# Cross-attention's output projection in three fp32r passes

## The chip, the cores and the metric

The kernel runs on one core of a Trainium2 chip. The metric is the device time of one execution in microseconds (us); the profile adds one execution with every instruction of every engine. Its engines are PE (TensorE, matmuls; PEld are its weight loads), DVE (VectorE), ACT (ScalarE), POOL (GpSimd) and SP (SyncE, which here only issues transfers).

## The reference

One Perceiver block over 32 sequences of 64 rows and 256 columns, in fp32:

```python
x = x + xattn(layernorm(x), ctx_512, ...)   # cross-attention: 16 heads of 16, causal
x = x + attn(layernorm(x), ...)             # self-attention: 16 query heads of 128, 4 key heads
x = x + ffn(layernorm(x), ...)              # RMS norm, quantised gated MLP
# in xattn, after softmax and the product with v:
out = out.transpose(0, 2, 1, 3).reshape(b, sq, H)   # 64 x 256 for each sequence
return out @ Wout.T                                 # 256 x 256
```

The change touches the last line, the output projection of cross-attention.

## The kernel before

The 2048 rows are 16 tiles of 128 rows; four tiles make a chunk (`CT` = 4, `CHUNKS` = 4). Cross-attention is phase 1 (to about 120 us), self-attention phase 2, the MLP phase 3. Each engine has its program written out by hand in program order; semaphores order the engines against one another, and a wait holds everything behind it on its engine.

In phase 1 the four engines walk over the tiles `n = c*CT + j` together. For a tile TensorE makes the scores (L1394, L1401), VectorE takes the maximum (L925) and subtracts it (L927), ScalarE does the exponential (L658), TensorE transposes the probabilities (L391), ScalarE copies them out of PSUM (L645), TensorE multiplies by v (`attend`, L1311), and VectorE divides by the row sum (`normalise_o`, L884 and L886). The end of a tile lags by two: while tile `j` has its scores made, tile `j - 2` is transposed (`transpose_o`, L391), copied out by ScalarE into `xoT` (`evacuate_oT`, L649), multiplied by the output weights on TensorE (`project`, L1333) and added to the residual by VectorE (`add_cross`, L893). `project` is a plain fp32 product: for each of two 128-row halves one matmul of `xoT` against 256 columns of `xwout`, and each of them stands in the trace as two records.

Other products are made in three passes over fp32r pairs: a value is split into a high part (the cast to fp32r) and a low part (the value less the high part), and `three_passes` (L1243 to L1247) adds high x high, low x high and high x low. The rows `hT` are split by ScalarE (L633, high) and VectorE (L876, `low_half`), and `q_front` then projects the queries of the next chunk from them. The weights of self-attention come in 20 pieces of 128x512 (`att_pieces`), which SyncE loads into a stage of two buffers (`load_piece`, L409) and GpSimd splits (`split`, L493 and L495): twelve pieces of the query, key and value weights, then eight of `wo_hi` and `wo_lo`. A piece is loaded only when GpSimd has used the one two before it. Between its pieces GpSimd also raises the variances of a chunk to the power -1/2 (`inv_root`, L485), which VectorE's `normalise` (L866) waits for; GpSimd's next piece in turn waits for those normalised rows (`p1_hn`).

SyncE's queue holds, in this order for each chunk, some pieces, sixteen small transfers that spread the keys into block-diagonal form (`spread_k`, L426), the context of a later chunk (L415), and, in between, rows of x. The two transfers of the output weights (L450) come early, at the end of the start-up loads. TensorE waits for all 20 pieces in phase 2 at the fourth pair of heads (`first and i == 3` in `phase_2`, ahead of the scores L1612); GpSimd goes on behind the pieces with a sum over partitions and with the quantisation of the MLP weights.

Of the kernel before, what the change touches and what calls it, by code (L numbers as in the profile page):

```python
# [37 lines left out]
P = 128  # L38
# [39 lines left out]
def build(nc, x, ctxT, x_wqT, x_wkT, x_wvT, x_woutT, a_wq, a_wk, a_wv, a_wo, f_norm, f_wgvT, f_woutT,  # L78
          c_ident, c_causal, c_cosq, c_cosk, out):
    es = ExitStack()  # L80
    with es:
# [46 lines left out]
        with ExitStack() as p1:  # L128
            def sb1(name, shape, dt=F32):
                return p1.enter_context(nc.sbuf_tensor(name, shape, dt))  # L130

            xwq_hi = sb1("xwq_hi", [P, KD, D], F32R)
            xwq_lo = sb1("xwq_lo", [P, KD, D], F32R)
            xwk = sb1("xwk", [P, D])
            xwv = sb1("xwv", [P, D])
            ctx_c = sb1("ctx_c", [P, 2, CR])

            kbd = sb1("kbd", [P, 2, CB, KD, HQ, SQ])
            kraw = sb1("kraw", [P, CB, KD, SQ])
            own = sb1("own", [P, HQ])  # L140
            xwout = sb1("xwout", [P, KD, D])
            vbd = sb1("vbd", [P, CB, OCT, 2, XV])
            on_sb = sb1("on_sb", [P, 2, D])
            xoT = sb1("xoT", [P, KD, P])
            pT_sb = sb1("pT_sb", [P, 2, 1024])

        with ExitStack() as p2:
# [31 lines left out]
        s_const = sem("constants_loaded")  # L179
        s_wv = sem("cross_wv_loaded")  # L180
        s_wout = sem("cross_wout_loaded")
        s_ctx = [sem(f"context_loaded{i}") for i in range(2)]
        s_x0 = sem("x_first_half_loaded")
        s_piece = [sem(f"piece_loaded{i}") for i in range(2)]
# [50 lines left out]
        p1_rc = sem("p1_sum_inverted")  # L235
        p1_on = sem("p1_o_normalised")
        p1_oT = sem("p1_o_transposed")
        p1_oe = sem("p1_oT_in_sbuf")
        p1_y = sem("p1_y_projected")
        p1_x = sem("p1_residual_updated")  # L240
# [53 lines left out]
        xwq_raw = pT_sb[:, 0, 0:KD * D].rearrange("p (k n) -> p k n", k=KD)  # L294
        s2_sb = sc_sb[:, 0, CR:2 * CR]
        pT2_hi, pT2_lo = (t[:, :, :].rearrange("p g (t n) -> p g t n", t=CT) for t in (pT_hi, pT_lo))
        u_sb = sc_sb[:, 0, 0:2 * D].rearrange("p (i d) -> p i d", i=2)
        ur_sb = stage[:, 0, :].rearrange("p (i d) -> p i d", i=2)
        ln_sb = stage[:, 1, :].rearrange("p (i d) -> p i d", i=2)
# [4 lines left out]
        def f32(ap):  # L304
            return ap.bitcast(F32)
# [90 lines left out]
        @block.sync  # L396
        def _(sp):
            def load_x(c):
                sp.dma_start(xres[:, c * CT:(c + 1) * CT, :],
                             x_d[:, c * CT:(c + 1) * CT, :]).then_inc(s_x[c], 16)  # L400

            def load_piece(i):

                if i >= 2:
                    sp.wait_ge(s_pieceused, i - 1)
                dst, src = stage[:, i % 2, :], (att_pieces + mlp_pieces)[i][0]
                if len(src.shape) == 3:
                    dst = dst.rearrange("p (k n) -> p k n", k=src.shape[1])
                sp.dma_start(dst, src).then_inc(s_piece[i % 2], 16)  # L409

            def load_ctx(c):
                if c >= 2:
                    sp.wait_ge(p1_v, c - 1)
                for r in range(2):
                    sp.dma_start(ctx_c[r * L:(r + 1) * L, c % 2, :], ctxT[:, c * CR:(c + 1) * CR]).then_inc(s_ctx[c % 2], 16)  # L415

            def spread_k(c):

                sp.wait_ge(p1_ke, c + 1)
                if c == 1:  # L420
                    sp.wait_ge(s_kzero, 1)
                for half in range(2):
                    bs = slice(half * CB // 2, (half + 1) * CB // 2)
                    for h in range(OCT):
                        rows = slice(h * XD, (h + 1) * XD)
                        sp.dma_start(kbd[rows, c % 2, bs, :, h % HQ, :], kraw[rows, bs, :, :]).then_inc(p1_kbd[half], 16)  # L426

            def load_slices(c):
                if c >= 1:
                    sp.wait_ge(s_abs, c * 2)  # L430
                for w, flat in zip(w_slices, (gv_flat, fo_flat)):
                    n = w.shape[1]
                    sp.dma_start(w, flat[:, c * n:(c + 1) * n]).then_inc(s_fpiece, 16)

            sp.dma_start(xres[:, 0:2, :], x_d[:, 0:2, :]).then_inc(s_x0, 16)
            sp.dma_start(xwq_raw, k_on_p(x_wqT)).then_inc(s_wq, 16)
            sp.dma_start(xres[:, 2:CT, :], x_d[:, 2:CT, :]).then_inc(s_x[0], 16)
            sp.wait_ge(s_ident, 16)
            for dst, src in ((causal, c_causal), (cosq, c_cosq), (cosk, c_cosk)):
                sp.dma_start(dst[:, :], src).then_inc(s_const, 16)  # L440
            for h in range(2):
                for m in range(KD):
                    sp.dma_start(xwv[h * L:(h + 1) * L, :].rearrange("p (r m c) -> p m r c", r=2, m=KD)[:, m, :, :],
                                 x_wvT[:, m * P:(m + 1) * P].rearrange("l (r c) -> l r c", r=2)).then_inc(s_wv, 16)
            load_x(1)
            load_ctx(1)
            load_piece(0)
            load_piece(1)
            for m in range(KD):
                sp.dma_start(xwout[m * SQ:(m + 1) * SQ, :, :],  # L450
                             x_woutT.rearrange("(m r c) n -> m c r n", r=2, m=KD)[m]).then_inc(s_wout, 16)
            load_x(2)
            for c in range(1, CHUNKS):
                for i in range(max(2, CHUNK_PIECES * c - 6), CHUNK_PIECES * c - 1):
                    load_piece(i)
                spread_k(c)
                if c < CHUNKS - 1:
                    load_ctx(c + 1)
                if c == 1:
                    load_x(3)  # L460
            load_slices(0)
            for i in range((CHUNKS - 1) * CHUNK_PIECES - 1, N_ATT):
                load_piece(i)
            for c in range(1, CHUNKS):
                load_slices(c)
            for i in range(N_ATT, N_ATT + N_MLP):
                load_piece(i)
            sp.wait_ge(p1_x, TILES)
            sp.dma_start(norm_w[:, :], f_norm.to_broadcast([P, D])).then_inc(s_norm, 16)
            for it in range(TILES):  # L470
                sp.wait_ge(p3_y, it + 1)
                sp.dma_start(out_d[:, bass.ds(it, 1), :], xres[:, bass.ds(it, 1), :]).then_inc(s_out, 16)
            sp.wait_ge(s_out, 16 * TILES)
# [3 lines left out]
        def _(pool):  # L477
# [20 lines left out]
            for half, (ready, done) in enumerate(((s_mv0, s_rstd0), (s_mv, s_rstd))):  # L498
                pool.wait_ge(ready, 1)
                two = slice(2 * half, 2 * half + 2)  # L500
                nc.gpsimd.tensor_tensor(rstd[:, 0, two], veps[:, 0, two], power[:, 0:2], ALU.pow).then_inc(done, 1)
            for c in range(CHUNKS):
                for i in range(CHUNK_PIECES):
                    if i == 1 and c + 1 == CHUNKS:
                        pool.wait_ge(p2_hn, CT)
                    split(c * CHUNK_PIECES + i)
                    if i == (1 if c == 0 else 0) and c + 1 < CHUNKS:
                        inv_root(0, c + 1, max(2 * c, 1) + 1)
                        pool.wait_ge(p1_hn, (c + 2) * CT)
                    if i == 3 and c == 1:  # L510
                        inv_root(1, 0, 4)

# [80 lines left out]
        def _(act):  # L593
# [52 lines left out]

            def evacuate_oT(c, o):
                act.wait_ge(p1_oT, c * CT + o + 1)
                nc.scalar.copy(xoT[:, :, :], psum[:, 7, D:2 * D]).then_inc(p1_oe, 1)  # L649

            def phase_1(c, more):
                for j in range(CT):
# [182 lines left out]
        def _(dve):  # L835
# [44 lines left out]
            def normalise_o(c, o):  # L880
# [6 lines left out]
                                        pv[:, :, 0:XD], per_head(small[:, 2 + i, :], XD),  # L887
                                        ALU.mult).then_inc(p1_on, 1)

            def add_cross(c, o):  # L890
                n = c * CT + o
                dve.wait_ge(p1_y, n + 1)
# [24 lines left out]
            def phase_1(c, more):  # L917

                first = not has(c, -1)
                for j in range(CT):  # L920
# [2 lines left out]
                    ps = bank(0, 2).rearrange("p (h k) -> p h k", h=XH)  # L923
                    dve.wait_ge(p1_s, n + 1)
                    nc.vector.tensor_reduce(small[:, i, :], ps, AX.X, ALU.max).then_inc(p1_mx, 1)  # L925
                    dve.wait_ge(p1_mx, n + 1)
                    nc.vector.tensor_tensor(s, ps, per_head(small[:, i, :], SQ),  # L927
                                            ALU.subtract).then_inc(p1_sh, 1)
# [71 lines left out]
            for it in range(1, CHUNKS - 1):  # L1000
                phase_1(it, True)
            phase_1(CHUNKS - 1, False)
            evacuate_q(0, 0)
            normalise_o(CHUNKS - 1, CT - 1)
            add_cross(CHUNKS - 1, CT - 2)
            evacuate_q(0, 1)


            def o_low(c, g, s, e):
# [232 lines left out]
        def _(pe):  # L1242
# [85 lines left out]
            def project(c, o):  # L1328
                pe.wait_ge(p1_oe, c * CT + o + 1)
                if c == 0 and o == 0:  # L1330
                    pe.wait_ge(s_wout, 16 * KD)
                for k in range(KD):
                    last = nc.tensor.matmul(psum[:, 7, 0:D], xoT[:, k, :], xwout[:, k, :],  # L1333
                                            start=k == 0, stop=k == KD - 1)
                last.then_inc(p1_y, 1)


# [404 lines left out]
```

## Time and profile before

| | |
|---|---|
| median of 3 runs | 487.9 us (487.8 to 488.16) |
| profiled execution, its own time | 489.19 us |
| its span, first to last instruction | 487.4 us |
| PE busy | 469.6 us, 96% of the span |
| DVE / ACT / POOL busy | 387.4 / 209.7 / 198.5 us |
| granted TensorE clock | 0.999 of full speed |
| 29.00 to 50.70: PE, DVE, POOL busy | 21.59, 16.23, 6.04 of 21.70 us |
| 50.70 to 82.30: PE, DVE, POOL busy | 30.45, 24.60, 15.94 of 31.60 us |
| 82.30 to 119.80: PE, DVE, POOL busy | 36.63, 23.59, 12.43 of 37.50 us |

Matmuls overlap in the array, so the busy time of PE counts a record until its modelled end; the step from one start to the next tells the pace. The chain that ended last is followed back from the last instruction to whatever released each one; an instruction that isn't on it can move a little without moving the end.

### The profile page before, as it was taken

What the parts mean: (1) busy time and instruction counts of PE and PEld (TensorE: products, weight loads), DVE (VectorE), ACT (ScalarE), POOL (GpSimd) and SP (SyncE); (2) the same over time, 40 slices, a digit from 0 to 9 for tenths busy, and PEclk for the clock granted to TensorE, in tenths of its full rate; (3) what the DMA queues carried; (4) which work ended last, traced back from release to release, by engine and by line L of the source; (5) the groups of instructions that cost most, each with busy time, mean ns of one, the idle gap of its engine ahead of it and who ended that gap; (6) DMA issues with size and microseconds to landing.
All of it is one profiled execution on the core that took longest, in us unless ns stands there. A gap on an engine that the chain in (4) does not pass through costs nothing.

```text
span 487.4 us, 11066 instructions
## 1 busy us (share of the span) xinstructions
PE 469.6 (96%) x4631; PEld 382.5 (78%) x4640; DVE 387.4 (79%) x792; ACT 209.7 (43%) x316; POOL 198.5 (41%) x190
## 2 busy tenths in 40 slices
PE   8799999999999999999999999999999999998994
PEld 3576766777788888888898888888888988775563
DVE  4777787675888887878988678899677798899994
ACT  3666555551662231222232333234143323568884
POOL 4333426170001299999640400041400014527895
PEclk9999999999999999999999999999999999999999
DMA  4734333520330011111000000000000000000111
GB/s 118 198 58 140 69 85 87 133 88 1 119 121 1 3 43 45 44 44 55 1 1 2 1 1 1 1 1 1 2 1 1 1 1 1 0 2 33 34 44 66
DMA packets 21345, 20.14 MB, mean 41 GB/s; under 512 B 9136, under 2 KB 17200, under 8 KB 21296
## 3 DMA queue, kind: packets, MB, share of 16 engines
q1 hardware_dynamic: 20832, 18.98, 13.4%
q8 instruction: 37, 0.61, 0.5%
q10 hardware_dynamic: 464, 0.46, 0.4%
q14 instruction: 12, 0.10, 0.1%
HBM read 15.76 MB, written 2.10 MB: 37 GB/s over the span
## 4 chain that ended last, share of the span: by engine, by line
PE 81%; POOL 5%; issue 3%; DVE 3%; SPq 2%; ACT 2%; DMA 2%; ACTq 0%; POOLq 0%; DVEq 0%
PE psum L1245 10%; PE psum L1247 9%; PE psum L1246 9%; PE psum L1507 7%; PE psum L1612 7%; PE psum L1509 6%; PE psum L1511 6%; PE psum L1494 6%; PE psum L391 6%; PE psum L1532 3%; PE psum L1311 2%; PE psum L1333 2%; SPq L426 2%; PE psum L1401 2%; PE psum L1577 2%
## 5 line engine op out<-in xcount | busy, mean ns | idle before, releaser
L1507 PE MATMUL psum<-wo_hi,oT_hi 128*128 128x256 f32 x256 | 77.6, 303 | 0.0
L710 ACT CAST oT_hi<-psum 128x512 fp32r<-128x512 f32 x64 | 34.4, 589 | 95.4 <-PE psum L1494 95.4
L1511 PE MATMUL psum<-wo_hi,oT_lo 128*128 128x256 f32 x256 | 72.0, 281 | 0.0
L1509 PE MATMUL psum<-wo_lo,oT_hi 128*128 128x256 f32 x256 | 72.0, 281 | 0.0
L485 POOL TENSOR_TENSOR rstd<-veps,power 128x4 f32<-128x4 f32 (+1 forms) x11 | 13.8, 1256 | 101.0 <-DVE mv L861 94.1
L814 ACT CAST pT_hi<-psum 128x512 fp32r<-128x512 f32 x32 | 18.8, 588 | 79.3 <-PE psum L391 79.3
L1507 PEld LDWEIGHTS psum<-wo_hi,oT_hi 128*128 128x128 f32 x256 | 48.1, 188 | 4.6
L1245 PE MATMUL psum<-hT_hi,wq_hi 128*128 128x512 f32 x128 | 51.3, 401 | 0.3 <-DVE kT L907 0.3
L913 DVE TENSOR_TENSOR qT_sb<-psum,cosq 128x512 f32<-128x512 f32 x64 | 43.7, 683 | 8.8 <-PE psum L1247 8.6
L1246 PE MATMUL psum<-hT_hi,wq_lo 128*128 128x512 f32 x128 | 50.1, 391 | 0.0
L1247 PE MATMUL psum<-hT_lo,wq_hi 128*128 128x512 f32 x128 | 50.0, 391 | 0.0
L1509 PEld LDWEIGHTS psum<-wo_lo,oT_hi 128*128 128x128 f32 x256 | 48.5, 189 | 0.6
L1511 PEld LDWEIGHTS psum<-wo_hi,oT_lo 128*128 128x128 f32 x256 | 48.1, 188 | 0.0
L1011 DVE TENSOR_TENSOR oT_lo<-psum,oT_hi 128x512 fp32r<-128x512 f32 x64 | 43.4, 682 | 2.4 <-ACT oT_hi L710 1.0
L1612 PE MATMUL psum<-kT,qT_sb 128*64 128x64 f32 x1024 | 36.9, 225 | 0.6 <-DVE qT_sb L913 0.6
L551 POOL TENSOR_TENSOR sc_sb<-sc_sb,norm_w 128x256 f32<-128x256 f32 x16 | 12.3, 771 | 60.5 <-DVE sc_sb L1058 60.5
L1612 PEld LDWEIGHTS psum<-kT,qT_sb 128*64 128x64 f32 x1024 | 32.4, 138 | 5.4 <-issue 1.2
L391 PE MATMUL psum<-ident,sc_sb 128*128 128x128 f32 x256 | 35.8, 273 | 0.5 <-ACT sc_sb L658 0.3
L391 PEld LDWEIGHTS psum<-ident,sc_sb 128*128 128x128 f32 x256 | 30.2, 140 | 5.6 <-DVE sc_sb L1163 0.8
L1144 DVE TENSOR_REDUCE small<-psum 128x8 f32<-128x512 f32 x32 | 22.0, 687 | 14.1 <-PE psum L1612 13.9
L1532 PE MATMUL psum<-wgv,uT_sb 128*128 128x512 bf16 x119 | 30.0, 379 | 0.9 <-DVE hid L1081 0.3
L527 POOL TENSOR_SCALAR stage<-stage,winv 128x512 f32<-128x512 f32 x12 | 24.2, 2016 | 13.2 <-DVE winv L1037 13.2
(159 smaller groups left out, 1139.4 us busy)
## 6 DMA issues: line engine op xcount, KB each, us to landing
stage<-a_wq SPq DMA_DIRECT2D x8, 256.0 KB, 3.3
stage<-a_wo SPq DMA_DIRECT2D x8, 256.0 KB, 2.6
wgv<-f_wgvT SPq DMA_DIRECT2D x4, 512.0 KB, 3.7
stage<-f_wgvT SPq DMA_DIRECT2D x8, 256.0 KB, 2.6
out<-xres SPq DMA_DIRECT2D x16, 128.0 KB, 1.7
xres<-x SPq DMA_DIRECT2D x3, 512.0 KB, 4.6
kbd<-kraw SPq DMA_DIRECT2D x48, 32.0 KB, 2.2
wdown<-f_woutT SPq DMA_DIRECT2D x4, 256.0 KB, 4.1
```

The source lines that it names most:

```text
L391: return nc.tensor.matmul(dst, src, idn, start=True, stop=True, is_transpose=True)
L710: nc.scalar.copy(o_rows(oT_hi, s, e), bank(4 + e).rearrange("p (t h q) -> p t h q", t=2, h=GH)).then_inc(p2_oh, 1)
L913: nc.vector.tensor_tensor(qT2[:, h % 2, :, :], bank(h % 2).rearrange("p (b k) -> p b k", b=CB), per_batch(cosq), ALU.mult).then_inc(p2_qe, 1)
L1011: nc.vector.tensor_tensor(o_rows(oT_lo, s, e), bank(4 + e).rearrange("p (t h q) -> p t h q", t=2, h=GH), f32(o_rows(oT_hi, s, e)), ALU.sub ...
L1245: nc.tensor.matmul(dst, w_hi, m_hi, start=k == 0, stop=False)
L1246: nc.tensor.matmul(dst, w_lo, m_hi, start=False, stop=False)
L1247: return nc.tensor.matmul(dst, w_hi, m_lo, start=False, stop=k == nk - 1)
L1507: nc.tensor.matmul(y, oT_hi[:, s, h, cs], wo_hi[:, a, :], start=a == 0 and t % 2 == 0, stop=False, skip_group_check=True)
L1509: nc.tensor.matmul(y, oT_hi[:, s, h, cs], wo_lo[:, a, :], start=False, stop=False, skip_group_check=True)
L1511: last = nc.tensor.matmul(y, oT_lo[:, s, h, cs], wo_hi[:, a, :], start=False, stop=a == AH - 1, skip_group_check=True)
L1532: last = nc.tensor.matmul(bank(banks + h), uT_sb[:, t % SLOTS, k * P:(k + 1) * P], wgv[:, k, c0 + h * HALF:c0 + (h + 1) * HALF], start=k = ...
L1612: last = nc.tensor.matmul(psum[e * SQ:(e + 1) * SQ, 3, b * SQ:(b + 1) * SQ], qT2[:, e, b, :], kT[:, i // 2, b * SQ:(b + 1) * SQ], start=Tr ...
```

## The change

The projection becomes three passes. The output weights are loaded into a free part of the MLP's weight tile (`xwout_raw`), and GpSimd splits them into `xwout_hi` and `xwout_lo` with a pair of instructions like that of a piece (`split_wout`), placed behind its wait for the second chunk's normalised rows. ScalarE's copy of the transposed output becomes the cast to `xoT_hi`. VectorE makes the low part (`oT_low`) for tile `j - 2` between the maximum and the subtraction of tile `j`; the last two stand among the first steps of self-attention. TensorE's `project` waits for that low part and issues six fp32r matmuls. The low parts lie in columns of `wo_lo` that belong to the last two weight pieces, so GpSimd waits for all 16 projections before it splits piece 18.

```diff
-            xwout = sb1("xwout", [P, KD, D])
+            xwout_hi = sb1("xwout_hi", [P, KD, D], F32R)
-            xoT = sb1("xoT", [P, KD, P])
+            xoT_hi = sb1("xoT_hi", [P, KD, P], F32R)
+        xwout_raw = wgv[:, 1, :].bitcast(F32)[:, 0:KD * D].rearrange("p (k n) -> p k n", k=KD)
+        xwout_lo = wo_lo[:, AH - KD:AH, :]
+        xoT_lo = wo_lo[:, AH - KD - 1, :].rearrange("p (k q) -> p k q", k=KD)
...
-                sp.dma_start(xwout[m * SQ:(m + 1) * SQ, :, :],
+                sp.dma_start(xwout_raw[m * SQ:(m + 1) * SQ, :, :],
...
+            def split_wout():
+                pool.wait_ge(s_wout, 16 * KD)
+                nc.gpsimd.tensor_scalar(xwout_hi[:, :, :], xwout_raw, 1.0, 0.0, ALU.mult,
+                                        ALU.add).then_inc(s_wosplit, 1)
+                pool.wait_ge(s_wosplit, 1)
+                nc.gpsimd.tensor_tensor(xwout_lo, xwout_raw, f32(xwout_hi[:, :, :]),
+                                        ALU.subtract).then_inc(s_wosplit, 1)
...
+                    if c * CHUNK_PIECES + i == N_ATT - 2:
+                        pool.wait_ge(p1_y, TILES)
                     split(c * CHUNK_PIECES + i)
                     if i == (1 if c == 0 else 0) and c + 1 < CHUNKS:
                         inv_root(0, c + 1, max(2 * c, 1) + 1)
                         pool.wait_ge(p1_hn, (c + 2) * CT)
+                        if c == 0:
+                            split_wout()
...
-                nc.scalar.copy(xoT[:, :, :], psum[:, 7, D:2 * D]).then_inc(p1_oe, 1)
+                nc.scalar.copy(xoT_hi[:, :, :], psum[:, 7, D:2 * D]).then_inc(p1_oh, 1)
...
+            def oT_low(c, o):
+                dve.wait_ge(p1_oh, c * CT + o + 1)
+                nc.vector.tensor_tensor(xoT_lo, psum[:, 7, D:2 * D].rearrange("p (k q) -> p k q", k=KD),
+                                        f32(xoT_hi[:, :, :]), ALU.subtract).then_inc(p1_oe, 1)
...
                     nc.vector.tensor_reduce(small[:, i, :], ps, AX.X, ALU.max).then_inc(p1_mx, 1)
+                    if has(c, j - 2):
+                        oT_low(c, j - 2)
                     dve.wait_ge(p1_mx, n + 1)
...
             phase_1(CHUNKS - 1, False)
+            oT_low(CHUNKS - 1, CT - 2)
             evacuate_q(0, 0)
             normalise_o(CHUNKS - 1, CT - 1)
             add_cross(CHUNKS - 1, CT - 2)
             evacuate_q(0, 1)
+            oT_low(CHUNKS - 1, CT - 1)
...
                 if c == 0 and o == 0:
-                    pe.wait_ge(s_wout, 16 * KD)
+                    pe.wait_ge(s_wosplit, 2)
                 for k in range(KD):
-                    last = nc.tensor.matmul(psum[:, 7, 0:D], xoT[:, k, :], xwout[:, k, :],
-                                            start=k == 0, stop=k == KD - 1)
+                    last = three_passes(psum[:, 7, 0:D], xoT_hi[:, k, :], xoT_lo[:, k, :],
+                                        xwout_hi[:, k, :], xwout_lo[:, k, :], k)
```

## Rows read from the trace of the kernel before

**Rows 1.** The chain that ended last: start us, us, what.

```profile
29.01 1.06 PE psum L1333 x4
...
50.75 0.63 POOL wq_hi L493
...
65.55 4.70 DMA stage<-a_wk
...
75.24 1.38 DVE hn L866 x4
76.62 1.14 DVE small L925
77.78 1.24 DVE sc_sb L927
...
82.31 0.50 PE psum L1245
...
140.43 1.08 PE psum L1612 x32
```

**Rows 2.** Line L1333: duration ns min/median/max, first and last start us.

```profile
L1333 PEld LDWEIGHTS psum<-xwout,xoT x64: 186/190/190, 28.9 to 119.2; 128*128 128x128 f32 x64
L1333 PE MATMUL psum<-xwout,xoT x64: 379/379/483, 28.9 to 119.4; 128*128 128x256 f32 x64
```

**Rows 3.** Timeline of PE around one projection: start us, us to the last end, what.

```profile
92.09 1.13 PE L1333 MATMUL psum<-xwout,xoT 128*128 128x256 f32 x4
93.15 0.41 PE L1394 MATMUL psum<-causal_bf,ident_bf 64*64 64x512 bf16 x4
```

**Rows 4.** Timeline of PE: self-attention's output projection, first, second and last of twelve.

```profile
142.38 0.39 PE L1507 MATMUL psum<-wo_hi,oT_hi 128*128 128x256 f32 x1
142.60 0.28 PE L1509 MATMUL psum<-wo_lo,oT_hi 128*128 128x256 f32 x1
...
143.81 0.28 PE L1511 MATMUL psum<-wo_hi,oT_lo 128*128 128x256 f32 x1
```

**Rows 5.** Timeline of all engines, 26 to 50 us, with the idle time before.

```profile
26.48 0.62 POOL L493 TENSOR_SCALAR wq_hi<-stage 128x512 fp32r<-128x512 f32 x1 [1.94 <-DVE hn L866]
...
28.42 0.62 POOL L493 TENSOR_SCALAR wq_hi<-stage 128x512 fp32r<-128x512 f32 x1
...
30.80 1.22 DVE L876 TENSOR_TENSOR hT_lo<-psum,hT_hi 128x1024 fp32r<-128x1024 f32 x1 [0.27 <-ACT hT_hi L633]
...
31.68 0.37 ACT L649 COPY xoT<-psum 128x256 f32<-128x256 f32 x1 [0.91 <-PE psum L391]
31.94 1.21 DVE L925 TENSOR_REDUCE small<-psum 128x16 f32<-128x1024 f32 x1
...
32.27 0.48 PE L1245 MATMUL psum<-hT_hi,xwq_hi 128*128 128x512 f32 x1
...
33.19 1.23 DVE L927 TENSOR_TENSOR sc_sb<-psum,small 128x1024 f32<-128x1024 f32 x1
...
43.83 0.62 POOL L493 TENSOR_SCALAR wq_hi<-stage 128x512 fp32r<-128x512 f32 x1 [13.43 <-DMA stage<-a_wq]
...
47.69 1.02 POOL L485 TENSOR_TENSOR rstd<-veps,power 128x4 f32<-128x4 f32 x1
...
48.95 0.42 DVE L893 TENSOR_TENSOR xres<-xres,psum 128x256 f32<-128x256 f32 x1 [0.33 <-PE psum L1333]
...
49.29 1.37 DVE L866 TENSOR_SCALAR hn<-xres,mv,rstd 128x256 f32<-128x256 f32 x4
```

**Rows 6.** Line L450, the loads of the output weights: first and last issue, landing.

```profile
L450 SPq DMA_DIRECT2D xwout<-x_woutT x2: 627/627/627, 14.5 to 15.2; - x2
...
DMA to landing us min/median/max: 5.4/5.9/6.5
```

**Rows 7.** Timeline, 90 to 118 us: self-attention's first rows and first key projection.

```profile
99.38 1.23 DVE L876 TENSOR_TENSOR hT_lo<-psum,hT_hi 128x1024 fp32r<-128x1024 f32 x1
...
101.15 0.48 PE L1245 MATMUL psum<-hT_hi,wkv_hi 128*128 128x512 f32 x1
```

More of the change, by code:

```diff
@@ L181, in build @@
         s_wout = sem("cross_wout_loaded")
+        s_wosplit = sem("cross_wout_split_steps")
         s_ctx = [sem(f"context_loaded{i}") for i in range(2)]
@@ L237, in build @@
         p1_oT = sem("p1_o_transposed")
+        p1_oh = sem("p1_oT_hi_ready")
         p1_oe = sem("p1_oT_in_sbuf")
```

## The prediction

> **What bounds the kernel now.** I read four views in this order: the granted clock, the table of windows, the chain that ended last, and then the timeline around each projection. The clock stands at the higher of its two levels throughout, so no time hides there. The chain is what the reader should look at first. From 29 to 49 us it runs over TensorE, and each output projection (L1333) stands on it with 1.06 us. Then it leaves TensorE. The normalised rows of the third chunk release GpSimd at 50.75, GpSimd releases SyncE, SyncE issues its transfers one after the other, and a load issued at 65.55 feeds GpSimd again. GpSimd's inverse root releases VectorE at 75.24. VectorE goes through maximum (76.62) and subtraction (77.78), and TensorE is back on the chain at 82.31 with the query projection [rows 1]. From there to the end of cross-attention, and through nearly all of self-attention, the chain is TensorE's. So a microsecond saved on TensorE counts before 49 us and after 82 us, and one saved between counts nothing: TensorE would only reach the query projection of 82.31 earlier and wait there for the low half of the rows.
>
> **The projection.** One projection is four records (64 in all, sixteen times [rows 2]). The first lasts 483 ns, the others 379, so its start costs 0.10 extra. The four take 1.13 to the end of the last, so the last starts at 92.09 + 1.13 - 0.38 = 92.84. Three steps from first to last, less the 0.10, are 0.65: 0.217 a record. The next matmul starts at 93.15, 0.31 after the last, 0.09 more than the pace [rows 3]. After the change six fp32r matmuls of the same shape stand there. The nearest row is the self-attention's own output projection, 128x128 weights and 256 columns in three passes: its first matmul is 0.11 longer, then ten steps take 143.81 - 142.60 = 1.21, which is 0.121 each [rows 4]. Start and exit I leave as they are. That gives 4 x 0.217 = 0.87 against 6 x 0.121 = 0.73, a saving of s = 0.14 for each projection. The bounds are 0.65 for six matmuls, if each ran at half an fp32 record (0.108, s = 0.22), and 1.13, if each took as long as a weight load, 188 ns (s = -0.26 [rows 2]). I take 0.14 because its row has the same shape and the same order of passes.
>
> **The low part on VectorE.** Sixteen subtractions of 128x256 from PSUM are added, each between a maximum and its subtraction. A row of that size from PSUM lasts 0.42 and lets the next one start 0.34 after it (48.95 to 49.29). The subtraction now starts 33.19 - 31.94 = 1.25 after the maximum, because it waits for the maximum's result. An instruction that doesn't wait starts 1.14 behind one of that length (30.80 to 31.94). So the low part starts at 1.14, the subtraction at 1.14 + 0.34 = 1.48, and the insertion delays it by d = 0.23; the upper bound is the whole 0.42 [rows 5]. ScalarE's copy becomes a cast of equal size, at no cost: it ends at 32.05, and VectorE asks for it at 31.94 + 1.14 = 33.08 [rows 5]. TensorE now waits for VectorE instead of ScalarE before a projection. By the rows above the low part of that tile ends at 33.08 + 0.42 = 33.5, and the projection behind it comes some 2.9 us later, so this wait is covered.
>
> **GpSimd.** It gets two instructions behind the second chunk's normalised rows, and the pieces behind them start that much later. A split pair takes 28.42 - 26.48 = 1.94. The new pair takes that place and ends at 28.4, before the first projection (1.06 on the chain from 29.01, its first record at 28.94 [rows 1, 2]). Its input is loaded by then: the two loads are issued by 15.2 and land within 6.5 us [rows 6]; they go to another buffer from the same place of SyncE's queue. The two pieces behind it start 1.94 later, into the 13.43 us in which GpSimd waits for its next load before 43.83 [rows 5]; without that cover it would cost 1.94. The wait for all sixteen projections holds back the last two weight pieces, and behind them the sum over partitions and the MLP quantisation. The last projection ends near 119.8, and two pairs later it is 123.7. TensorE asks for all pieces only ahead of the scores at 140.43 [rows 1], 16 us later, and SyncE's next loads into that stage stand behind slices that ScalarE releases in the same stretch.
>
> **The sum.** *To 50.75.* The first projection's gain goes: the low half of the second chunk's rows ends at 32.02 and the query projection that needs it starts at 32.27, so after some 0.03 for the signal 0.22 is spare; delayed by d = 0.23 it costs 0.01 [rows 5]. The next three gain 3 x 0.14 = 0.42. VectorE starts the normalisation 0.41 earlier than 49.29; it could gain at most some 0.55, as the inverse root ends at 48.71 [rows 5]. *To 82.31.* The 0.41 passes through GpSimd, SyncE and the load, and the maximum at 76.62 is that much earlier; one insertion stands on the chain before 77.78. Left: 0.41 - 0.23 = 0.18. *From 82.31.* Seven projections are TensorE's, 7 x 0.14 = 0.98. The tightest place is the first key projection of self-attention: its rows' low part ends at 100.61, it starts at 101.15 [rows 7], and that 0.54 shrinks by d and by what TensorE gains up to there beyond the rows, without closing. Self-attention then starts 0.18 + 0.98 = 1.16 earlier, and nothing behind it depends on an absolute time. The profiled span goes from 487.4 to 486.2 and its own time from 489.19 to 488.0. Its time is 1.3 above the median of the three runs; against that median of 487.9 the forecast is 486.7. As a formula the gain is 10 s - 2 d + 0.22.
>
> **Rivals.** *The insertion at full length.* With d = 0.42 the gain is 1.40 - 0.84 + 0.22 = 0.78: 487.1. For it speaks that the subtraction's own wait might be taken up only when VectorE is empty; against it the 0.34 step of the rows. *Sixteen instead of ten.* If neither VectorE nor the chain over SyncE held TensorE back, 16 x 0.14 = 2.24: 485.7; the chain of 50 to 82 speaks against it. *Passes at half an fp32 record.* With s = 0.22 and the cap of 0.55, 0.54 - 0.23 + 7 x 0.22 = 1.85: 486.0. Against it stand all the steps of 0.121 in the row of the same shape. The Trainium skill (FP8 and Floating Point Precision, TensorE Precision Notes) counts true FP32 as four passes through the array; three for four at equal length would be this rival's time, and no trace of before shows three passes that short. *Slower: weight loads set the pace.* The loads grow from four to six for each projection, each 188 ns. If they didn't overlap, s = -0.26, TensorE would bind in all sixteen places, and 16 x 0.26 is 4.2: 492.1. From 0.155 a pass on (16 x 0.06 = 1.0) the kernel would be slower by more than can be told from no change. Against it: loads of the same length hide behind matmuls 0.121 apart. The Trainium skill (TensorE: Matmul & The Clock Gate, Back-to-back issue gap) says that the spacing is set by weight load and matmul together, which is why I keep it; the trace agrees that the step is longer than half an fp32 record. *The split comes late, or a wait not seen here takes the gain.* If GpSimd's pair took twice as long, it would end at 30.4, 1.4 after the first projection is due, and 1.16 is gone: 488.0 at most.
>
> **How the numbers follow.** The measurement tells 0.2%, 1.0 us, from no change. Chances: forecast 0.46 (with s from 0.12 to 0.22 and d up to 0.42 its own range is 486.0 to 487.3), insertion at full length 0.22, sixteen 0.06, shorter passes 0.07, late split or lost gain 0.12, weight loads 0.07. Faster by over 0.2% are sixteen, shorter passes, 0.41 of the forecast and 0.02 of the full insertion: 0.56. Slower are the weight loads and 0.01 of the lost gain: 0.08. The rest, 0.36, lies within. The range from 485.9 to 488.0 leaves out the sixteen and the weight loads, 0.13.
>
> **What would show it.** Right: 96 matmul records on the output weights some 0.12 apart; sixteen new subtractions of 0.42 on VectorE, with 1.48 from a maximum to its subtraction; GpSimd's new pair from 26.5 to 28.4; the third chunk's normalisation near 48.9, the query projection of 82.31 near 82.1, the last projection over 1.0 earlier. Wrong: a step of 0.15 or more between passes, TensorE waiting for the low part before a projection, or a maximum that starts late and moves the exponentials, and with them the low halves, past TensorE.

## The result, and the profile after

The changed kernel takes 485.46 us (median of 7 runs, 484.87 to 486.3) against 487.97 for the kernel before (7 runs, 487.28 to 489.08): a ratio of 0.995, 95% interval 0.9938 to 0.9962. It is 2.5 us faster. The forecast of 486.7 had the direction, but the time lies below its range. The profiled execution of the changed kernel took 484.87 with a span of 483.1.

The new projection first. These are the records on the output weights, as in [rows 2], with duration in ns (min/median/max) and first and last start:

```profile
L1271 PE MATMUL psum<-xwout_hi,xoT_hi x32: 277/332/386, 28.7 to 116.7; 128*128 128x256 f32 x32
L1272 PE MATMUL psum<-xwout_hi,wo_lo x32: 280/281/282, 28.9 to 116.8; 128*128 128x256 f32 x32
L1273 PE MATMUL psum<-wo_lo,xoT_hi x32: 278/282/284, 29.0 to 116.9; 128*128 128x256 f32 x32
L909 DVE TENSOR_TENSOR wo_lo<-psum,xoT_hi x16: 408/414/425, 27.2 to 115.0; 128x256 fp32r<-128x256 f32 x16
```

TensorE's timeline around the first projection, which answers to [rows 3]:

```profile
28.66 0.39 PE L1271 MATMUL psum<-xwout_hi,xoT_hi 128*128 128x256 f32 x1
28.89 0.28 PE L1272 MATMUL psum<-xwout_hi,wo_lo 128*128 128x256 f32 x1
29.01 0.28 PE L1273 MATMUL psum<-wo_lo,xoT_hi 128*128 128x256 f32 x1
29.12 0.28 PE L1271 MATMUL psum<-xwout_hi,xoT_hi 128*128 128x256 f32 x1
29.24 0.28 PE L1272 MATMUL psum<-xwout_hi,wo_lo 128*128 128x256 f32 x1
29.36 0.28 PE L1273 MATMUL psum<-wo_lo,xoT_hi 128*128 128x256 f32 x1
29.57 0.41 PE L1420 MATMUL psum<-causal_bf,ident_bf 64*64 64x512 bf16 x4
```

The first step is longer, then a pass starts every 0.12. From the projection's start to the next work it is 29.57 - 28.66 = 0.91, against 93.15 - 92.09 = 1.06 before [rows 3]: s = 0.15.

The other engines, from the timeline, as in [rows 5]:

```profile
26.03 1.22 DVE L947 TENSOR_REDUCE small<-psum 128x16 f32<-128x1024 f32 x1
26.20 0.62 POOL L509 TENSOR_SCALAR xwout_hi<-wgv 128x512 fp32r<-128x512 f32 x1 [2.02 <-DVE hn L883]
26.90 1.27 POOL L512 TENSOR_TENSOR wo_lo<-wgv,xwout_hi 128x512 fp32r<-128x512 f32 x1
27.16 0.41 DVE L909 TENSOR_TENSOR wo_lo<-psum,xoT_hi 128x256 fp32r<-128x256 f32 x1
27.50 1.21 DVE L951 TENSOR_TENSOR sc_sb<-psum,small 128x1024 f32<-128x1024 f32 x1
28.14 0.62 POOL L498 TENSOR_SCALAR wq_hi<-stage 128x512 fp32r<-128x512 f32 x1
...
43.74 0.62 POOL L498 TENSOR_SCALAR wq_hi<-stage 128x512 fp32r<-128x512 f32 x1 [11.67 <-DMA stage<-a_wq]
...
47.63 1.01 POOL L490 TENSOR_TENSOR rstd<-veps,power 128x4 f32<-128x4 f32 x1
48.24 0.42 DVE L915 TENSOR_TENSOR xres<-xres,psum 128x256 f32<-128x256 f32 x1 [0.18 <-PE psum L1273]
48.68 1.38 DVE L883 TENSOR_SCALAR hn<-xres,mv,rstd 128x256 f32<-128x256 f32 x4
```

From maximum to subtraction it is 27.50 - 26.03 = 1.47, against 1.25 before [rows 5]: d = 0.22. GpSimd's pair stands from 26.20 to 28.14, ahead of the first projection, and its cost is taken out of a wait that is now 11.67 instead of 13.43. The normalisation at 48.68 follows the inverse root (47.63 + 1.01 = 48.64) without room: the cap that the prediction named is reached.

Now the chain that ended last, which answers to [rows 1]. It is where the forecast went wrong:

```profile
52.88 0.32 PE psum L1271
...
60.10 0.32 PE psum L1271
...
61.04 0.42 DVE xres L915
...
63.48 1.13 DVE small L947
64.61 0.33 DVE wo_lo L909
64.94 1.13 DVE sc_sb L951
...
68.01 0.34 DVE xres L915
...
72.00 0.32 PE psum L1271
...
77.58 0.32 PE psum L1271
...
80.93 0.27 PE psum L1271
```

The path over GpSimd, SyncE and the load issued at 65.55 [rows 1] is gone. Between 50 and 82 us the chain is now TensorE's, with one piece of VectorE from 61 to 68. Four of the five projections of this stretch stand on it (the one at 65.6 lies beside VectorE), and one inserted low part.

To compare executions I cut each into four stretches by its timeline. A is the start of the normalised rows of the second chunk, B the same of the third (before: 49.29), C the fourth chunk's query projection (before: 82.31), D the first scores of self-attention (before: 117.59), E VectorE's last residual (before: 483.17). Differences between starts in us; the last column is C less the start of GpSimd's first instruction on the a_wk piece, which is the load of 65.55 (before: 82.31 - 70.32).

| kernel and execution | A to B | B to C | C to D | D to E | C less split |
|---|---|---|---|---|---|
| before, profiled | 24.27 | 33.02 | 35.28 | 365.58 | 11.99 |
| before, second profile (e1) | 24.28 | 32.52 | 35.29 | 365.64 | 12.08 |
| before, a_wk early (e3) | 24.27 | 32.52 | 35.34 | 365.55 | 14.20 |
| before, a_wq early (e10) | 24.27 | 32.51 | 35.34 | 365.42 | 12.10 |
| before, a_wk late (e11) | 24.27 | 33.76 | 35.35 | 365.50 | 12.00 |
| insertions alone (e6) | 24.32 | 32.73 | 35.33 | 365.54 | 12.29 |
| after, profiled | 23.94 | 32.02 | 34.42 | 365.35 | 12.19 |
| after, second profile (e2) | 24.68 | 32.84 | 34.42 | 365.38 | 12.22 |
| after, a_wk early (e4) | 23.84 | 32.10 | 34.41 | 365.41 | 13.37 |
| after, a_wk late (e5) | 23.89 | 33.54 | 34.43 | 365.35 | 12.22 |
| passes alone (e7) | 23.66 | 32.10 | 34.42 | 365.44 | 12.01 |
| low part behind (e8) | 25.13 | 32.35 | 34.42 | 365.45 | 12.26 |
| after, a_wq early (e9) | 23.85 | 32.11 | 34.42 | 365.42 | 12.24 |
| after, both early (e12) | 23.83 | 32.10 | 34.41 | 365.36 | 12.92 |

Two kinds of values stand in the column from B to C. Where the last column is well above 12.2 the load had come early, and the stretch is 32.52 for the kernel before and 32.10 for the changed one. Where the load is late, C follows the split by 12.0, or by 12.2 with an insertion between, and the stretch is whatever the load makes it. Some profiles lie close to both: e1 and e10 have 12.08 and 12.10 and still 32.52 and 32.51.

### The profile page after: what moved, and what is told of

Its sections match the earlier page's. It is cut to its first block, busy times and chain, and to the rows that moved or that the text cites. A ratio compares the mean times of both kernels' runs of the same rounds, so it can differ in the third digit from the quotient of the medians.

```text
span 483.1 us, 11158 instructions
## 1 busy us (share of the span) xinstructions
PE 467.9 (97%) x4672; PEld 383.7 (79%) x4672; DVE 391.7 (81%) x808; ACT 209.6 (43%) x316; POOL 200.4 (41%) x192
## 4 chain that ended last, share of the span: by engine, by line
PE 86%; POOL 3%; issue 3%; DVE 3%; ACT 2%; DMA 1%; ACTq 0%; POOLq 0%; DVEq 0%
PE psum L1271 11%; PE psum L1273 10%; PE psum L1272 10%; PE psum L1533 8%; PE psum L396 7%; PE psum L1638 7%; PE psum L1535 6%; PE psum L1537 6%; PE psum L1520 6%; PE psum L1337 3%; PE psum L1558 3%; PE psum L1427 2%; PE psum L1603 2%; ACT pT_sb L662 1%; PE psum L393 1%
## 5 line engine op out<-in xcount | busy, mean ns | idle before, releaser
L568 POOL TENSOR_TENSOR sc_sb<-sc_sb,norm_w 128x256 f32<-128x256 f32 x16 | 12.2, 771 | 60.5 <-DVE sc_sb L1084 60.5
L1558 PE MATMUL psum<-wgv,uT_sb 128*128 128x512 bf16 x128 | 31.4, 380 | 0.3 <-DVE hid L1107 0.3
```

The costliest lines, as they stand in the source:

```text
L1558: last = nc.tensor.matmul(bank(banks + h), uT_sb[:, t % SLOTS, k * P:(k + 1) * P], wgv[:, k, c0 + h * HALF:c0 + (h + 1) * HALF], start=k = ...
```

## The experiments

**e1 and e2: both kernels once more.** No edit.

> The kernel before, unchanged, for a second profile. Theory 'load': the forecast was too small because it took the landing of piece 9 (4.7 us behind its issue in the first profile, 3.6 in the changed kernel's) as fixed. If that landing varies from execution to execution of the same kernel, it is below 4.3 here, the inverse root of chunk four ends up to 1.1 earlier, and the fourth query projection starts at most 0.3 earlier (82.31 before), since TensorE had only 0.26 of slack there. Rival 'order': the change itself shortens the landing, because it shifts the loads against each other; then 4.6 to 4.8 us here again and the fourth query projection within 0.1 of 82.3 after the first projection's start is subtracted.

> The changed kernel, unchanged, for a second profile. Theory 'load': landing of piece 9 anywhere from 3.5 to 4.8; where it is near 4.7 the fourth query projection starts up to 1.1 later than in the first profile of this kernel (80.93), since the inverse root (73.39) and VectorE's residual (73.36) ended there together. Rival 'order': 3.6 again and 80.9 again.

The kernel before took 487.56 (span 485.8), the changed one 487.06 (span 485.2); these are single executions. The chain of e1, the same view as [rows 1]:

```profile
65.67 1.22 DVE sc_sb L927
...
68.84 0.34 DVE xres L893
...
72.82 1.06 PE psum L1333 x4
...
78.56 1.06 PE psum L1333 x4
...
82.06 0.24 PE psum L1245
```

The same kernel, another execution, and the projections stand on the chain between 50 and 82 us. The a_wk piece was issued at 65.81 and used at 69.74, 3.93 later; in the execution that the prediction was made from it was 70.32 - 65.55 = 4.77. So that chain was one execution's late load, with TensorE 0.50 behind it (33.02 against 32.52); at most 0.3 had been expected. (The chain counts a piece from the modelled end of the one before it, here 82.06; the projection's own start, which the table takes, is 81.82.) In e2 the changed kernel met the opposite luck: its a_wq piece reached GpSimd at 45.00 instead of 43.74, and its a_wk piece took 4.61, and both stretches are longer by 0.7 to 0.8.

**e3 and e4: the a_wk piece loaded early, in either kernel.** SyncE issues it ahead of the next context's transfers, when the keys of the third chunk are spread:

```diff
                 for i in range(max(2, CHUNK_PIECES * c - 6), CHUNK_PIECES * c - 1):
-                    load_piece(i)
+                    if i != 9:
+                        load_piece(i)
                 spread_k(c)
+                if c == 2:
+                    load_piece(9)
```

> The kernel before with piece 9 loaded ahead of the third context chunk's load, not behind it, so that the piece lands some 2 us earlier. Theory 'load': it stood on the chain to the fourth query projection, but TensorE was only 0.26 behind it: 0.2 to 0.3 us faster than before, 487.7. Rival 'TensorE alone' (the projection's saving counts in all sixteen places because TensorE, not the load, sets this stretch): no change, within 0.1. A full microsecond faster would contradict both.

> The changed kernel with piece 9 loaded ahead of the third context chunk's load. Theory 'load': in executions where the load lands late the changed kernel still waits for it, up to 1.1 us; without it the time is 0.2 to 0.8 below the changed kernel's 485.46, about 485.0, and the runs lie closer together. Rival 'TensorE alone': 485.4 to 485.5.

Before: 487.4 (12 runs), ratio to before 0.9987 (0.9973 to 1.0). After: 485.67 (6 runs), 0.9946 (0.9926 to 0.9965). The interval of e3 does not tell the 0.2 to 0.3 expected from nothing, and e4 is not at the 485.0 expected but nearer to its rival's 485.4 to 485.5: what these two runs show, they show in the stretches. With this load out of the way the two differ by 1.7 in their medians, and the stretch from B to C by 32.52 - 32.10 = 0.42. The forecast had that stretch at a loss of 0.23. It is TensorE's there, with or without the change.

**e5: the a_wk piece late, in the changed kernel.** Two small transfers are repeated ahead of it on SyncE's queue:

```diff
+                    if i == 9:
+                        for r in range(2):
+                            sp.dma_start(causal[r * SQ:(r + 1) * SQ, :], c_causal[r * SQ:(r + 1) * SQ, :]).then_inc(s_const, 16)
                     load_piece(i)
```

> The changed kernel with two small loads (the mask once more, 32 KB in all) ahead of piece 9 in SyncE's queue, so that piece 9 is issued some 1.2 us later. Theory 'load': in the changed kernel the inverse root behind this piece ends together with VectorE's residual, so there is no slack and the delay is paid in full: 0.9 to 1.3 slower than the changed kernel, about 486.6. Rival 'TensorE alone': unchanged, 485.3 to 485.6.

487.67 (11 runs), ratio to before 0.9992 (0.9982 to 1.0003). Not all of that is the load. Six of the eleven executions have a mean granted clock of 0.996, like profiled executions in which the clock dipped (last section); the changed kernel's seven have 0.999 or 1.0. The other five have a median of 486.97, 1.5 above the changed kernel's 485.46. The chain of the profile, one of those five, shows the path of the prediction, insertion included:

```profile
65.47 1.41 SPq L462
66.92 0.60 SPq L462
67.56 2.84 DMA stage<-a_wk
70.48 0.63 POOL wkv_hi L501
...
75.41 1.38 DVE hn L886 x4
76.79 1.14 DVE small L950
77.92 0.33 DVE wo_lo L912
78.25 1.14 DVE sc_sb L954
81.42 1.24 DVE hT_lo L896
82.70 0.51 PE psum L1274
```

Counted from the first normalisation statistics, the split came at 66.19 instead of the profile after's 64.66, 1.53 later, and the stretch from B to C is 33.54 - 32.02 = 1.52 longer. So in the changed kernel TensorE and this load are tied; there is no slack to hide a later load in. That refutes the reading that TensorE alone sets the stretch, whatever the load does.

**e6: the insertions without the passes.** All splits and low parts are made, but the projection is a plain fp32 product of the cast high part with the raw weights, so the low parts are not used:

```diff
-                    last = three_passes(psum[:, 7, 0:D], xoT_hi[:, k, :], xoT_lo[:, k, :],
-                                        xwout_hi[:, k, :], xwout_lo[:, k, :], k)
+                    last = nc.tensor.matmul(psum[:, 7, 0:D], f32(xoT_hi[:, k, :]), xwout_raw[:, k, :],
+                                            start=k == 0, stop=k == KD - 1)
```

> The changed kernel with the projection as one fp32 product again (high part of the rows against the unsplit weights; the low part and the split are still made but not multiplied), so only the additions are left: VectorE's low part, GpSimd's pair, the later wait. If the insertion costs 0.23 in one place and nothing where there was 0.22 spare, as predicted: 0.2 to 0.3 slower than before, 488.2. Rival 'insertion at full length': 0.6 slower, 488.6. Rival 'insertion everywhere' (VectorE binds in each tile): 16 x 0.23 = 3.7 slower.

487.6 (11 runs) against 487.69, ratio 0.9989 (0.9977 to 1.0): the time shows no loss, where 0.2 to 0.3 had been expected. The stretches show a small one, 0.04, 0.21 and 0.04 against e1. VectorE's timeline has the same insertion as in the changed kernel: the maximum starts at 26.67 and its subtraction at 28.14, 1.47 later.

**e7: the passes without the insertions.** VectorE makes no low part; the third of the three products, low part by high weights, is replaced by the high part by the high weights once more. `oT_low` is taken out in its three places and the cast releases the projection:

```diff
-                    if has(c, j - 2):
-                        oT_low(c, j - 2)
...
-                    last = three_passes(psum[:, 7, 0:D], xoT_hi[:, k, :], xoT_lo[:, k, :],
+                    last = three_passes(psum[:, 7, 0:D], xoT_hi[:, k, :], xoT_hi[:, k, :],
```

> The changed kernel without VectorE's low part (the pass that needs it multiplies the high part twice, and TensorE waits for ScalarE's cast as before the change). Theory 'load' with TensorE setting the middle stretch too: 0.5 in the first (capped by the inverse root), 5 x 0.15 = 0.75 in the second, 7 x 0.15 = 1.05 in the third: 2.3 faster than before, 0.4 faster than the changed kernel in like executions, about 485.1 to 485.6. As the prediction counted (middle stretch at nothing): 0.42 + 0.98 + 0.1 = 1.5 faster, 486.5. Rival 'insertion at full length': 0.8 faster than the changed kernel, 484.7.

485.56 (6 runs), ratio 0.9954 (0.9936 to 0.9971): the time of the changed kernel. In the profile the stretch from A to B is 23.66, 0.18 below the 23.84 of e4, which is the insertion's price there and lies near d. From B to C this execution was set by its load (12.01 behind the split), so that an insertion's price there can't be read from it. Where the load sets the stretch the price is the difference of the last column: 12.22 in e5 against 12.00 in e11, 0.22.

**e8: the low part behind the subtraction** instead of ahead of it.

```diff
-                    if has(c, j - 2):
-                        oT_low(c, j - 2)
                     dve.wait_ge(p1_mx, n + 1)
...
                                             ALU.subtract).then_inc(p1_sh, 1)
+                    if has(c, j - 2):
+                        oT_low(c, j - 2)
```

> The changed kernel with the low part behind the subtraction instead of ahead of it. The exponential, and with it the high and low halves of the next rows, is no longer delayed: 0.2 to 0.3 faster where the insertion stands on the chain (the fourth query projection). Against that, the low part ends 1.2 later after the maximum, and in the third tile, where TensorE projects 2.6 after the maximum started, the projection waits some 0.2. Together -0.2 to +0.1 against the changed kernel, 485.2 to 485.6. Rival 'projection waits in each tile': 1 us slower or more.

486.17 (5 runs), ratio 0.9958 (0.9943 to 0.9972): not better than the place of the change, and the intervals overlap; 485.2 to 485.6 had been expected. In this place TensorE does wait for the low part, by 0.15, 1.10 and 0.58 before three projections, where the profile after has no such wait. The longest of them stands behind a late load. The lines of SyncE's queue, of GpSimd and VectorE, and of that projection:

```profile
38.86 1.84 SPq L404 DMA_DIRECT2D xres<-x  x1
40.75 1.00 SPq L414 DMA_DIRECT2D stage<-a_wq  x2
...
44.98 0.62 POOL L498 TENSOR_SCALAR wq_hi<-stage 128x512 fp32r<-128x512 f32 x1 [12.82 <-DMA stage<-a_wq]
...
48.88 1.01 POOL L490 TENSOR_TENSOR rstd<-veps,power 128x4 f32<-128x4 f32 x1
49.93 1.38 DVE L883 TENSOR_SCALAR hn<-xres,mv,rstd 128x256 f32<-128x256 f32 x4 [1.16 <-POOL rstd L490]
...
54.09 0.38 PE L1271 MATMUL psum<-xwout_hi,xoT_hi 128*128 128x256 f32 x1 [1.10 <-DVE wo_lo L909]
```

The issue of the x load lasted 1.84 where the profile after has 0.59; the piece behind it came 1.24 later, the inverse root too, and VectorE stood idle for 1.16. This is the 25.13 in the table.

**e9 and e10: the a_wq piece early, in either kernel.** It is issued ahead of the context and x transfers of the same place:

```diff
                 for i in range(max(2, CHUNK_PIECES * c - 6), CHUNK_PIECES * c - 1):
-                    load_piece(i)
+                    if i != 4:
+                        load_piece(i)
                 spread_k(c)
+                if c == 1:
+                    load_piece(4)
```

> The changed kernel with one move on SyncE's queue: the a_wq piece that GpSimd splits behind its long wait (start 43.74 in the profile after, 44.98 and 45.00 in two other profiles with the changed kernel's arithmetic) is loaded ahead of the two context loads and the x load instead of behind them, about 1.9 us earlier. Theory: TensorE sets the time wherever no load is late, and this load is late by 1.25 us in some executions, because the x load's issue ahead of it takes 0.59 us in some and 1.84 us in others; then the inverse root at 47.63 comes at 48.88 and the time rises from about 485.0 to about 486.3. With the load out of that place the upper group should go: median 484.7 to 485.2, and the second inverse root ends before 47.5 in the profile. Rival, that the spread between executions comes from elsewhere (the clock, the start): median 485.5 as before the move, with both groups kept.

> The same move of the same load in the kernel before. There the inverse root had 0.35 us more of slack, since the stretch from the second chunk's normalised rows to the third's took 24.3 us against 23.9. Theory: median 487.2 to 487.5, so that the two kernels with the load early differ by 2.0 to 2.4 us, which is what ten or eleven projections at 0.15 each and a little of the rest make. Rival, that part of the 2.5 us came from loads that were late in the kernel before and not in the changed one: the two differ by 1.2 to 1.7 here.

After: 485.38 (6 runs, 485.26 to 486.59; 484.7 to 485.2 had been expected), ratio 0.9949 (0.9928 to 0.9969). Before: 487.64 (12 runs), 0.9999 (0.9984 to 1.0014). In the profile of e9 the inverse root starts at 45.89 instead of 47.63 and the stretch from A to B is 23.85, 0.09 less than in the profile after: the cap is lifted. But two of the six executions still took over 486, so this load is not the only cause of the longer ones. The two kernels differ by 2.3, which speaks for the projections and against luck with loads.

**e11: the a_wk piece late, in the kernel before.** The edit of e5.

> The kernel before with two small loads put ahead of the a_wk piece on SyncE's queue, as in the run of the changed kernel that this was tried on, so that the piece is issued about 1.2 us later. If the load set the stretch from 49 to 82 us in the kernel before, as the prediction took it from the profiled execution, the whole 1.2 us is paid: 488.9. If TensorE set it in most executions and the load was just behind, some 0.4 us of it are hidden: 488.3 to 488.6. If the load had much room, nothing: 487.7.

488.3 (12 runs) against 487.62, ratio 1.0007 (0.9992 to 1.0021). The medians differ by 0.7, within the uncertainty. In the profile C follows the split by 12.00, and the stretch is 33.76: the load sets it, as in the first profile. Counted from B the split came 1.32 later than in e1 and the stretch is 1.24 longer: the kernel before has 0.1 of room for that load, the changed one none that can be read.

**e12: both pieces early, in the changed kernel.**

```diff
-                    load_piece(i)
+                    if i not in (4, 9):
+                        load_piece(i)
                 spread_k(c)
                 if c < CHUNKS - 1:
+                    load_piece(4 if c == 1 else 9)
                     load_ctx(c + 1)
```

> The changed kernel with both late loads moved ahead: the a_wq piece ahead of the second chunk's context and x loads, the a_wk piece ahead of the third chunk's context load. Theory, that only TensorE then sets the stretches to 82 us: median 484.6 to 485.2, no upper group. Rival, that a load moved back by these (context, x) becomes the late one, or that the upper group comes from elsewhere: 485.5 or more.

485.21 (6 runs; five of them 484.88 to 485.33, one 486.93), ratio 0.9943 (0.9922 to 0.9965). It is the lowest median of all, 0.25 below the changed kernel, which its interval can't tell apart; the execution at 486.93 has a mean granted clock of 0.996. With no load late, the changed kernel's gain is all there.

## Why the prediction was half right

**The sizes held.** The projection saves 0.15 where 0.14 was forecast. The fp32r pass takes 0.12 with a weight load each, as the row of the same shape had it [rows 4]; neither passes at half an fp32 record nor weight loads that set the pace came. The Trainium skill (FP8 and Floating Point Precision, TensorE Precision Notes) counts true fp32 as four passes; the trace has 0.217 / 2 = 0.108 for half a record and 0.12 for an fp32r pass, so three for four holds in the count and not quite in the length. The insertion delays the subtraction by 0.22 where 0.23 was forecast, not by the whole 0.42. GpSimd's pair lies under its wait. The first projection gains nothing: from A to the first query projection it is 32.02 - 24.74 = 7.28, and 32.27 - 25.02 = 7.25 before. TensorE waits for no low part. The first key projection keeps its cover, though only just. In the timeline that answers to [rows 7] the low half now ends at 98.91, 0.18 ahead of its user:

```profile
97.68 1.23 DVE L893 TENSOR_TENSOR hT_lo<-psum,hT_hi 128x1024 fp32r<-128x1024 f32 x1 [0.33 <-ACT hT_hi L654]
...
99.09 0.48 PE L1271 MATMUL psum<-hT_hi,wkv_hi 128*128 128x512 f32 x1
```

The wait for all sixteen projections holds GpSimd up to 117.26, and its last piece is done by 121.3, 16 us ahead of the scores (137.66 now) that ask for it.

**The step that failed** is the first part's sentence that a microsecond saved on TensorE between 49 and 82 us counts nothing, and with it the sum's term "to 82.31", which takes off an insertion of 0.23 and adds nothing for TensorE's four projections. The chain that it was read from is true of that one execution. Its a_wk piece reached GpSimd 4.77 after its issue; in the other eight profiles with the load in that place it was 3.65 to 4.61. A sign of it was at hand: the profiled execution took 489.19, 1.3 above the median of the others, and the forecast took its chain for theirs. When the load is not late, TensorE holds the stretch in both kernels (32.52 and 32.10), and four of the five projections count: 4 x 0.15 less one insertion of about 0.2 is 0.4, and 0.42 is measured. The prediction should have asked how far TensorE stood behind the load: the timeline of before had the answer, only 0.26 us of idle time on TensorE ahead of the query projection:

```profile
82.31 0.50 PE L1245 MATMUL psum<-hT_hi,xwq_hi 128*128 128x512 f32 x1 [0.26 <-DVE hT_lo L876]
```

That is counted from a modelled end. In e1 the same projection starts 0.24 ahead of that end, so the room was 0.50, and a load that is there 0.5 earlier leaves the stretch to TensorE; in e1 it took 0.84 less. The rival called sixteen instead of ten had the mechanism half right: not sixteen, but fourteen, less one insertion. The formula becomes 14 s - d in place of 10 s - 2 d + 0.22.

**The sum as measured,** by the executions with no late load (the kernel before in e1 and e3, the changed one in e12): A to B 24.27 - 23.83 = 0.44 (forecast 0.41), B to C 32.52 - 32.10 = 0.42 (forecast -0.23), C to D 35.3 - 34.41 = 0.9, six projections, and D to E 0.14 in the mean of all profiles of the kernel before (365.54) and of the eight with three passes (365.40), the last projection (forecast 0.98 for both). Together 1.9, and 14 x 0.15 - 0.22 is 1.88.

**What stays open.** The medians differ by 2.2 to 2.5 (487.62 against 485.38 and 485.21 in one set of runs, 487.97 against 485.46 in another), 0.3 to 0.6 more than that sum. The lowest executions, 484.87 and, among 23 of the kernel before, 486.99, differ by 2.1. Two things on record narrow this. Where the same load was moved in both kernels, and executions with a mean granted clock under 0.999 are left out, the medians differ by 487.36 - 485.60 = 1.76 (e3, e4) and 487.45 - 485.38 = 2.07 (e10, e9), on either side of the sum. And the end differs: from the last residual's end to the end of the span it is 3.74, 2.52, 3.11, 3.06 and 2.13 in the five profiles of the kernel before (before, e1, e3, e10, e11), and 2.11 to 2.13 in all eight with three passes and in e6. The outputs' transfers land 1.7 us after issue in the median, and up to 3.3 in the profile before, 2.9 in e1 and 2.6 in the profile after. So a part of the rest probably lies in the end, which was often later in the kernel before. Why it was, and whether the change moves it, is not shown: e6, with a time like that of the kernel before, has the short end too. The runs of e9 and e12 are also too few to show that moving the loads removes the longer executions.

## What to carry to other kernels

The chain that ended last is one execution's; before a stretch is written off because a load sets it, look at how far the next engine stands behind. Where that is a few tenths and the load's landing varies by a microsecond, both set the time by turns, and a faster TensorE is paid wherever the load comes early. When two resources are tied like this, move the load ahead in both kernels before judging either: it takes that load's luck out of the comparison. And look at the granted clock of each execution before a median of few runs is put down to an edit: in e5 it was 0.996 in six of eleven. An insertion behind a wait on the engine's own result costs its start-to-start step less that wait's bubble, here 0.22 of 0.42.

## What the hardware showed beyond that

The same load of 256 KB from the same place of the queue took 3.65 to 4.77 us from its issue to the instruction that waited for it; it was 4.77 and 3.93 in two executions of the kernel before and 3.65 and 4.61 in two of the changed one, so the kernel alone does not set it. The issue of the x load that starts between 38 and 40 us lasted 0.59 in ten of the fourteen profiles and 1.03 to 1.84 in the other four, and everything behind it on SyncE's queue shifted with it.

TensorE's clock fell to its lower level for part of one stretch, ahead of the normalised rows of the second chunk, in four of the fourteen profiles, of both kernels (e3, e4, e7, e10), whose mean over the execution is 0.994 to 0.996. The windows of e10 (each row: length, busy time and count of PE, PEld, DVE, ACT, POOL, granted clock, DMA share, GB/s):

```profile
16.00:20.00 4.00, 2.27 (x60) 1.71 (x56) 3.33 (x6) 3.87 (x6) 0.90 (x2) 1.00 0.90 233
20.00:24.00 4.00, 3.70 (x24) 2.08 (x12) 3.41 (x11) 1.94 (x3) 3.85 (x4) 0.57 0.52 146
```

and of e12, where it did not fall:

```profile
16.00:20.00 4.00, 2.27 (x61) 1.67 (x57) 3.18 (x6) 3.68 (x6) 0.40 (x1) 1.00 0.89 237
20.00:24.00 4.00, 3.66 (x56) 2.21 (x48) 3.89 (x11) 1.85 (x2) 3.83 (x5) 1.00 0.54 144
```

A mean of 0.57 lies between the lower level (1.2 GHz, 0.5) and the higher. TensorE was busy for 2.27 of the 4 us ahead of it in both. In the kernel before, the normalised rows of the second chunk came 22.29 (e10) and 22.48 (e3) after the first statistics, and 20.89 to 21.26 in the three profiles without the dip: it costs 1.0 to 1.6 us there. It explains some of the longest executions, not all (486.59 in e9 had a clock of 1.0). Without the executions under 0.999 the medians of the kernel before are 487.62 to 487.77 in three sets of runs, 487.62 to 487.97 with them: at most 0.2 of the difference between the kernels.
